# Attention over 16 images: every TensorE product of the steps written as products of 32 output rows, a separate end for the last head pair, the last sums in two parts

## The diff under test

All 128- and 96-row products of the steps are split by a new function into products of 32 output rows, which take 32 columns of the weights each and the same moving data. The sums of a head pair, until now all in the first part of an extra, are done in two parts, the second one product later. The last projection, the last sums and the last four pair sums leave the steps. Behind the steps TensorE now sums the last pair from the quad and the four tiles of the ring, VectorE takes the reciprocals of the sums straight from the bank, and the last projection goes into four banks of its own, started ahead with the parts that are there, ended with three products of the two halves of the heads for each quarter, and stored in four quarters.

```diff
+            def in_groups(to, weights, moving, start, stop):
+                for at in range(0, weights.shape[-1], D):
+                    last = pe.matmul(to[at:at + D, :], weights[:, at:at + D], moving, start=start, stop=stop)
+                return last
...
-                pe.matmul(max_ps[:, bank, :], q_stack[0:STACK, par, h, P * tile:P * (tile + 1)],
+                in_groups(max_ps[:, bank, :], q_stack[0:STACK, par, h, P * tile:P * (tile + 1)],
                           k_stack[0:STACK, par, h, HALF * half:HALF * (half + 1)],
-                          start=True, stop=True).then_inc(max_filled[bank], 1)
+                          True, True).then_inc(max_filled[bank], 1)
...
-                pe.matmul(scores_ps[:, u_bank(s, u), :],
+                in_groups(scores_ps[:, u_bank(s, u), :],
...
-                    pe.matmul(to, hi[:, 0, :], a_hi, start=True, stop=False)
+                    in_groups(to, hi[:, 0, :], a_hi, True, False)
...
-                elif kind == "sums" and part == 0:
-                    pe.wait_ge(pairs_added, READY[-1] * (PAIRS * st.summed(i) + i + 1))
-                    for q in range(QUAD_AT, PAIRS_A_HEAD):
+                elif kind == "sums":
+                    if part == 0:
+                        pe.wait_ge(pairs_added, READY[-1] * (PAIRS * st.summed(i) + i + 1))
+                    for q in ((QUAD_AT,), range(QUAD_AT + 1, PAIRS_A_HEAD))[part]:
...
+            pe.wait_ge(extra_freed, extras)
+            pe.wait_ge(pairs_added, READY[-1] * LAST + READY[QUAD_AT])
+            for n in range(RING + 1):
+                for half in range(HALVES):
+                    for a in range(2):
+                        at, cols = D * (2 * half + a), slice(HALF * half, HALF * (half + 1))
+                        summed = prob_pairs[:, a, QUAD_AT, cols] if n == 0 else probs[:, a, n - 1, cols]
+                        last = pe.matmul(extra_ps[at:at + D, :], ones[:, 0:D], summed, start=(n == 0), stop=(n == RING))
+            last.then_inc(extra_filled, 1)
...
+                product(0, last_bank(i), wp_hi[:, :, o], wp_lo[:, :, o], attn_a_hi[:, n], attn_a_lo[:, n], None)
+            pe.wait_ge(heads_hi_ready, LAST + 1)
+            pe.wait_ge(heads_lo_ready, LAST + 1)
...
+                pe.matmul(last_bank(i), wp_hi[rows, 1, o], heads_hi[rows, :], start=False, stop=False)
+                pe.matmul(last_bank(i), wp_lo[rows, 1, o], heads_hi[rows, :], start=False, stop=False)
+                pe.matmul(last_bank(i), wp_hi[rows, 1, o], heads_lo[rows, :], start=False,
+                          stop=True).then_inc(last_projected, 1)
...
+            act.wait_ge(divided, LAST + 1)
+            act.wait_ge(attn_moved, MOVE * ATTN_MOVES * LAST)
+            nc.scalar.copy(heads_hi[:, :], heads_out[:, :]).then_inc(heads_hi_ready, 1)
...
+                    if st.attend and s % PAIR == 1 and not (k == LAST and q > QUAD_AT):
...
+            nc.vector.reciprocal(inv_sb[:, :], extra_ps[:, :]).then_inc(inverted, 1)
...
+            nc.vector.tensor_tensor(heads_out[:, :], heads_ps[:, :], inv_sb[:, :], ALU.mult).then_inc(divided, 1)
...
+                dve.wait_ge(last_projected, i + 1)
+                nc.vector.scalar_tensor_tensor(out=x_res[:, t, n], in0=last_bank(i), scalar=proj_unscale[0:OM, 0:1],
+                                               in1=x_res[:, t, n], op0=ALU.mult, op1=ALU.add).then_inc(y_ready, 1)
```

More of the change, by code:

```diff
@@ L115 @@
 ATTN_MOVES = 4
+LAST = PAIRS * BATCH - 1
+QUARTERS = 4
 STACK_MOVES = 6
@@ L133, in __init__ @@
         self.tail = 0 <= at - 1 < BATCH
+        self.closing = at == BATCH
         self.qk_slots = {-2: QK_FIRST_SLOTS, -1: QK_SECOND_SLOTS}.get(at, QK_SLOTS)
@@ L152, in extra @@
             return "qk", len(QK_SLOTS) + QK_LATE_SLOTS.index(s)
-        if self.tail and s in PROJ_SLOTS:
+        if self.tail and not self.closing and s in PROJ_SLOTS:
             return "proj", PROJ_SLOTS.index(s)
-        if s in SUMS_SLOTS and (self.tail if SUMS_SLOTS[s] == PAIRS - 1 else self.attend):
+        if s in SUMS_SLOTS and (self.tail and not self.closing if SUMS_SLOTS[s] == PAIRS - 1 else self.attend):
             return "sums", SUMS_SLOTS[s]
@@ L186, in due @@
             return [(self.b, self.parity, at // every)]
-        if at % every == 0 and -SLOTS <= at < 0 and self.tail:
+        if at % every == 0 and -SLOTS <= at < 0 and self.tail and not (self.closing and at == -every):
             return [(self.b - 1, 1 - self.parity, (at + SLOTS) // every)]
@@ L205, in run_steps @@
         extras = st.ordinal(SLOTS)
+    return extras
 def due(count):
@@ L334, in group_norm_attention @@
         y_stored = sem("y_stored")
+        last_projected = sem("last_projected")
+        y_ready = sem("y_ready")
         def qk_bank(st, i):
@@ L340, in qk_bank, with last_bank @@
             return heads_ps[:, :] if i == 1 else (scores_ps[:, i - 2, :] if i < 5 else max_ps[:, 0, :])
+        def last_bank(i):
+            return scores_ps[0:OM, i, :] if i < SCORE_BANKS else max_ps[0:OM, 0, :]
         block = ctx.enter_context(nc.Block())
@@ L491, in step @@
                         load_x(b + 4)
-                    if s == SLOTS - 1 and st.tail:
+                    if s == SLOTS - 1 and st.tail and not st.closing:
                         sp.wait_ge(extra_freed, st.ordinal(PROJ_SLOTS[-1]) + 1)
@@ L497, in _ @@
             run_steps(step)
-            sp.wait_ge(y_stored, MOVE * (BATCH + 1))
+            for i in range(QUARTERS):
+                t, half = divmod(i, 2)
+                n = slice(HALF * half, HALF * (half + 1))
+                sp.wait_ge(y_ready, i + 1)
+                sp.dma_start(out[BATCH - 1, OM * t:OM * (t + 1), n], x_res[:, t, n]).then_inc(y_stored, MOVE)
+            sp.wait_ge(y_stored, MOVE * (BATCH + QUARTERS))
         @block.tensor
@@ L552, in fill @@
                     to = extra_ps[:, C * part:C * (part + 1)]
[L553 to L557, removed]
+                    in_groups(to, xhat_a_hi[:, par, n], w_hi[:, 0, o], True, False)
+                    in_groups(to, xhat_a_hi[:, par, n], w_lo[:, 0, o], False, False)
+                    in_groups(to, xhat_a_lo[:, par, n], w_hi[:, 0, o], False, False)
+                    in_groups(to, xhat_b[:, par, n], w_hi[:, 1, o], False, False)
+                    second = in_groups(to, xhat_b[:, par, n], w_lo[:, 1, o], False, True)
                     last = second if part == 1 else None
@@ L576, in fill @@
                                                  start=(q == QUAD_AT), stop=(q == PAIRS_A_HEAD - 1))
+                    last = last if part == 1 else None
                 if last is not None:
@@ L582, in product @@
                 if part == 0:
-                    pe.matmul(to, hi[:, 0, :], a_hi, start=True, stop=False)
-                    pe.matmul(to, lo[:, 0, :], a_hi, start=False, stop=False)
-                    pe.matmul(to, hi[:, 0, :], a_lo, start=False, stop=False)
-                    return None
-                pe.matmul(to, hi[:, 1, :], b, start=False, stop=False)
-                return pe.matmul(to, lo[:, 1, :], b, start=False, stop=True)
+                    in_groups(to, hi[:, 0, :], a_hi, True, False)
+                    in_groups(to, lo[:, 0, :], a_hi, False, False)
+                    in_groups(to, hi[:, 0, :], a_lo, False, False)
+                    return None
+                in_groups(to, hi[:, 1, :], b, False, False)
+                return in_groups(to, lo[:, 1, :], b, False, True)
             def score(st, s, u):
@@ L599, in score @@
                     pe.wait_ge(probs_ready, g - SCORE_BANKS + 1)
-                pe.matmul(scores_ps[:, u_bank(s, u), :],
+                in_groups(scores_ps[:, u_bank(s, u), :],
                           k_stack[0:SHIFTED, st.parity, h, P * tile:P * (tile + 1)],
                           q_stack[0:SHIFTED, st.parity, h, HALF * half:HALF * (half + 1)],
-                          start=True, stop=True).then_inc(scores_ready, 1)
+                          True, True).then_inc(scores_ready, 1)
             def weigh(b, par, s):
@@ L637, in step @@
                             row_max(st, s, u)
-            run_steps(step)
+            extras = run_steps(step)
+            pe.wait_ge(extra_freed, extras)
[7 more added lines that the diff above has]
+            last.then_inc(extra_filled, 1)
+            for bank in range(MAX_BANKS):
+                pe.wait_ge(max_read[bank], MAX_UNITS * BATCH)
+            pe.wait_ge(attn_moved, MOVE * ATTN_MOVES * LAST)
+            for i in range(QUARTERS):
+                t, half = divmod(i, 2)
+                o, n = slice(OM * t, OM * (t + 1)), slice(HALF * half, HALF * (half + 1))
+                product(0, last_bank(i), wp_hi[:, :, o], wp_lo[:, :, o], attn_a_hi[:, n], attn_a_lo[:, n], None)
+            pe.wait_ge(heads_hi_ready, LAST + 1)
+            pe.wait_ge(heads_lo_ready, LAST + 1)
+            for i in range(QUARTERS):
+                t, half = divmod(i, 2)
```

(30 more changed lines are left out.)

## What the kernel has to compute

```python
def _L0_conv_ref(x, qkv_w, proj_w, proj_b):
    B, C, H, W = x.shape          # 16, 192, 32, 32
    N = H * W
    xt = x.reshape(B, C, N).transpose(0, 2, 1)
    qkv = jnp.einsum('bnc,oc->bno', xt, qkv_w)
    qkv = qkv.reshape(B, N, 3, NUM_HEAD, DIM_HEAD).transpose(2, 0, 3, 1, 4)   # 6 heads of 32
    q, k, v = (qkv[0], qkv[1], qkv[2])
    attn = jnp.einsum('bhnd,bhmd->bhnm', q, k) * SCALE
    attn = jax.nn.softmax(attn, axis=-1)
    out = jnp.einsum('bhnm,bhmd->bhnd', attn, v)
    out = out.transpose(0, 2, 1, 3).reshape(B, N, C)
    out = jnp.einsum('bnc,oc->bno', out, proj_w) + proj_b
    return out.transpose(0, 2, 1).reshape(B, C, H, W)
...
x = x + _L0_conv_ref(_gn(x), L0_conv_qkv_w, L0_conv_proj_w, L0_conv_proj_b)
```

## Where the time went without the edit

| | before |
|---|---|
| time, median of 3 runs | 1589.49 us (1588.39 to 1589.64) |
| time of the profiled execution | 1588.74 us |
| its span | 1586.9 us |
| busy, share of the span | PE 94%, POOL 83%, ACT 75%, DVE 73% |
| busy in 800 to 900 us | PE 99.13, POOL 89.51, ACT 81.23, DVE 78.50 us; clock 1.00 |
| busy in 1560 to 1588 us | PE 9.44, DVE 2.99, ACT 1.67, POOL 2.41 us; clock 0.50 |
| L524 and L600, PE | 1536 products each |
| L615, PE | 3072 instructions (1536 products), 606 ns of one |
| projection result, L921 DVE | 64, 737 ns of one |
| pair sums, L793 POOL | 384, 2358 ns of one; the last four in one run from 1534.84 to 1544.12 us |
| loads of x_res and stores of out, issue to landing | 5.4 us and 4.9 us (median of 16) |

### Profiler output for the unedited kernel

How to read it: one execution, slowest core, us unless ns; L and a number is a source line. 1 busy time by engine, 2 the same in 40 slices (tenths; PEclk the granted TensorE clock), 3 DMA queues, 4 the chain that set the end, 5 groups by cost and what they waited for, 6 DMA issues and landing times.

```text
span 1586.9 us, 24547 instructions
## 1 busy us (share of the span) xinstructions
PE 1494.0 (94%) x8800; PEld 515.2 (32%) x8800; DVE 1165.1 (73%) x2022; ACT 1197.4 (75%) x2001; POOL 1318.7 (83%) x645
## 2 busy tenths in 40 slices
PE   3799999999999999999999999999999999999972
PEld 1233333333333333333333333333333333333220
DVE  4887877887787788778778877877887787877600
ACT  2277887978788797878879787887978787776850
POOL 4168988989899898989989898998989898888980
PEclk9799999999999999999999999999999999999995
DMA  3422161604325161522526152252515033241112
GB/s 102 80 38 65 42 108 36 120 23 104 58 61 108 50 105 37 100 49 65 104 54 104 44 93 45 71 99 54 108 42 93 17 82 61 55 83 39 35 48 60
DMA packets 86106, 108.87 MB, mean 69 GB/s; under 512 B 38240, under 2 KB 50912, under 8 KB 85984
## 3 DMA queue, kind: packets, MB, share of 16 engines
q1 hardware_dynamic: 85984, 107.30, 32.5%
HBM read 42.98 MB, written 13.15 MB: 35 GB/s over the span
## 4 chain that ended last, share of the span: by engine, by line
PE 68%; ACT 9%; DMA 8%; POOL 5%; SPq 4%; DVE 3%; issue 3%; POOLq 0%; DVEq 0%; ACTq 0%
PE heads_ps L615 17%; PE max_ps L524 16%; PE scores_ps L600 15%; PE extra_ps L574 6%; DMA sums_spread<-sums_sb 6%; ACT probs L729 5%; PE extra_ps L583 3%; POOL prob_pairs L793 3%; SPq L416 2%; PE extra_ps L587 2%; PE extra_ps L588 2%; PE extra_ps L585 2%; PE extra_ps L584 2%; POOL prob_pairs L799 1%; ACT xhat_a_hi L692 1%
## 5 line engine op out<-in xcount | busy, mean ns | idle before, releaser
L892 DVE TENSOR_REDUCE half_max<-max_ps 128x1 f32<-128x512 f32 x1536 | 984.3, 684 | 283.2 <-PE max_ps L524 272.8
L729 ACT ACTIVATE probs<-scores_ps,exp_scale 128x512 f32<-128x512 f32 x1536 | 974.7, 698 | 283.8 <-PE scores_ps L600 273.7
L793 POOL TENSOR_TENSOR prob_pairs<-probs 128x1024 f32<-128x1024 f32 x384 | 896.1, 2358 | 164.6 <-ACT probs L729 164.0
L524 PE MATMUL max_ps<-k_stack,q_stack 96*128 96x512 f16 x1536 | 588.7, 384 | 9.6 <-DVE half_max L892 4.8
L600 PE MATMUL scores_ps<-q_stack,k_stack 98*128 98x512 f16 x1536 | 582.5, 381 | 9.3 <-ACT probs L729 7.5
L615 PE MATMUL heads_ps<-probs,v_sb 128*32 128x512 f32 x3072 | 410.0, 606 | 1.7 <-ACT probs L729 0.8
L524 PEld LDWEIGHTS max_ps<-k_stack,q_stack 96*128 96x128 f16 x1536 | 150.4, 98 | 279.9 <-issue 105.9
L799 POOL TENSOR_TENSOR prob_pairs<-prob_pairs 128x1024 f32<-128x1024 f32 x96 | 224.1, 2355 | 0.0
L600 PEld LDWEIGHTS scores_ps<-q_stack,k_stack 98*128 98x128 f16 x1536 | 150.3, 98 | 180.1 <-ACT probs L729 39.6
L574 PE MATMUL extra_ps<-prob_pairs,ones 128*32 128x512 f32 x1152 | 134.3, 599 | 5.8 <-POOL prob_pairs L793 5.8
L615 PEld LDWEIGHTS heads_ps<-probs,v_sb 128*32 128x32 f32 x3072 | 61.0, 108 | 151.7 <-issue 130.2
(11 more groups left out here) (118 smaller groups left out, 926.1 us busy)
## 6 DMA issues: line engine op xcount, KB each, us to landing
q_stack<-qk_hi SPq DMA_DIRECT2D x96, 128.0 KB, 4.2
k_stack<-qk_hi SPq DMA_DIRECT2D x96, 128.0 KB, 5.7
inv_sb<-inv_rows SPq DMA_DIRECT2D x48, 256.0 KB
x_res<-x SPq DMA_DIRECT2D x16, 768.0 KB, 5.4
out<-x_res SPq DMA_DIRECT2D x16, 768.0 KB, 4.9
x_sb<-x SPq DMA_DIRECT2D x16, 512.0 KB, 6.6
x_sb<-x SPq DMA_DIRECT2D x32, 256.0 KB, 7.9
q_stack<-qk_lo SPq DMA_DIRECT2D x48, 128.0 KB, 4.4
```

Of the source, the lines that this page charges most:

```text
L524: pe.matmul(max_ps[:, bank, :], q_stack[0:STACK, par, h, P * tile:P * (tile + 1)], k_stack[0:STACK, par, h, HALF * half:HALF * (half + 1)] ...
L729: nc.scalar.activation(probs[:, a, s % RING, HALF * half:HALF * (half + 1)], scores_ps[:, u_bank(s, u), :], ACT.Exp, scale=exp_scale[:, 0: ...
L793: nc.gpsimd.tensor_tensor(prob_pairs[:, a, q, :], probs[:, a, (s - 1) % RING, :], probs[:, a, s % RING, :], ALU.add).then_inc(pairs_added, 1)
L892: nc.vector.tensor_reduce(half_max[:, a, tile, half:half + 1], max_ps[:, bank, :], AX_X, ALU.max).then_inc(max_read[bank], 1)
```

## Timing with the edit

New time over old: 0.9636, so faster.

| | before | after |
|---|---|---|
| time, median | 1588.94 us (1588.12 to 1589.64, 4 runs) | 1531.28 us (1528.46 to 1533.18, 4 runs) |
| ratio | | 0.9636, 95% interval 0.9619 to 0.9653 |
| span of the profiled execution | 1586.9 us | 1528.9 us |

The account below looks back on a forecast made before the run. The prediction took TensorE to bound the steps, and DMA round trips and a half-clock TensorE the end. From 1589.5 us it took 64 for the steps and 23 for the end: 1502 us, 8 times in 10 between 1465 and 1572.

Parts of the forecast that it names:

- The price of changing width: Steps: changing the array between 128- and 32-row products costs about 0.24 us a slot, 92 us in 384 slots.
- The side-by-side run of four f16 pieces: Steps: four f16 products of 32 rows run side by side, so a 128-row product still takes about 0.22 us.
- issuing four times the instructions: Steps: 5 ns taken back in each of some 4,600 products, 23 us.
- the slower kernel that it feared: Steps: issue-bound groups take 0.26 us for 0.22, costing 184 us; kernel ends about 1658 us; slower given 0.15.
- What the steps would keep: Steps: 64 us left of the 92 after 23 us for issue and some 5 us for GpSimd.
- a GpSimd close to full: Steps: GpSimd, busy 89.51 of 100 us, comes close to full; some 5 us taken back.
- the transposes: Steps: named as the exception where changes of the array do not fall away; no size given.
- The split sums: Steps: sums of a head pair in two parts, said to hardly count; no time booked.
- The end: Behind the steps: x_res loads earlier, last store at about 1559 instead of 1582.15, 23 us less.

## Review

### Why the prediction came out as it did

**The main cause, in numbers.** The kernel is 57.7 us faster, and kernels with its parts add up to that. The new end alone took 1564.13 us where the kernel before took 1588.56 beside it, 24.4 us less. With the products cut into groups of 32 rows as well it took 1546.20, 17.9 less, and with the split sums on top 1531.28, 14.9 less. The groups alone, with the old end and whole sums, won 15.2 us (1573.34).

**The price of changing width: right.** The prediction read from the gaps between products that going from 128-row to 32-row products and back costs 0.24 us in every slot, 92 us in all. The trace after has 218 ns where 309 stood and 860 where 998 stood, 88 us in 384 slots. That it is the width that costs was shown by pieces of 64 rows beside value products of 32: two pieces took the same 0.22 us, the gaps were 0.32 and 0.99 us again, and the kernel took 1595.11 us. The Trainium skill, TensorEngine Tiling (Array Packing), section Tiling Modes, says that changing the tiling mode drains the engine. The trace agrees, with 0.09 us on the way in and 0.14 on the way back.

**The side-by-side run of four f16 pieces: right, and cheaper than said.** The prediction took off 23 us for issuing four times the instructions, an estimate for which it had no row. Nothing of it was there: 218 ns from product to product before and after. So the slower kernel that it feared, with groups bound by their issue at 1658 us, did not come about.

**What the steps would keep: the step that failed.** The prediction left 64 us for the steps, 92 less 23 for issue and 5 for a GpSimd close to full. Until the last value product the changed kernel won 31.7 us, and without the split sums, with groups and new end, it won 17.9 us over the end alone. Two things were mis-sized. The first is the transposes. The prediction named them as an exception and still counted their slots: their product of 16 rows keeps both changes of width, such a slot won 0.02 us instead of 0.23, and three in each of 16 steps make some 10 us. The second and larger is what the other engines and the transfers hold back, for which 5 us were booked: TensorE's idle time in the steps alone went from 20.0 to 46.8 us, and waits shorter than the modelled ends of the matmuls do not show in it.

In the stretch from slot 3 to slot 14 of a step ScalarE was busy 39.42 of 41.63 us before. Windows over that stretch and the rest of one step in the kernel before (us, PE, PEld, DVE, ACT, POOL busy, clock, DMA share, GB/s), and over slots 4 to 9 of the same step:

```profile
735.61:777.24 41.63, 41.30 (x254) 14.75 (x253) 33.66 (x57) 39.42 (x67) 39.23 (x19) 1.00 0.61 115
777.24:827.91 50.67, 49.81 (x298) 17.07 (x297) 38.59 (x69) 35.16 (x61) 42.51 (x22) 1.00 0.14 39
739.55:761.28 21.73, 21.40 (x131) 7.79 (x130) 19.47 (x34) 21.25 (x37) 21.23 (x10) 1.00 0.40 89
```

The same three in the changed kernel:

```profile
718.17:758.74 40.57, 39.53 (x671) 17.52 (x666) 33.59 (x57) 38.84 (x66) 39.17 (x18) 1.00 0.61 119
758.74:807.13 48.39, 47.55 (x713) 23.01 (x709) 38.85 (x70) 35.93 (x61) 43.11 (x23) 1.00 0.15 42
721.90:743.42 21.52, 20.48 (x367) 8.95 (x362) 19.35 (x35) 21.20 (x37) 21.15 (x10) 1.00 0.40 87
```

In the first stretch TensorE has 11 value products, 2.5 us to win by the gaps, and 1.1 us was won. ScalarE and GpSimd had 2.2 and 2.4 us of room, but not evenly: in slots 4 to 9 ScalarE was idle for 0.5 us only, and there 0.2 us was won where the gaps held 1.4. The prediction used averages of 100 us, 81.23 for ScalarE and 89.51 for GpSimd, which mix this full stretch with the emptier one behind it. In the second stretch, with 13 value products, the room was there, and 2.3 us of 3.0 are won in this step. In others a stall eats them: in the next step of the same trace the second stretch took 51.79 us. That ScalarE sets the pace of slots 4 to 9 is read from these windows; no run made it faster. Why slot 23 takes 3.03 us for 2.85, with VectorE busy without a gap in both, stays open.

**That stall, shown by a run.** The small reciprocal of the first pair's sums in a step waits for a DMA that takes 9 to 11 us from issue to landing in most steps of both kernels, where the other pairs' takes 1.9; the stretch's DMAs move 115 to 119 GB/s. The faster TensorE reaches the wait earlier. With the reciprocal one slot later in VectorE's order the changed kernel took 1521.86 us, about 10 us less, and the kernel before 1583.73, 5.0 less. So about 5 us of the lost gain hang on this one wait. The other growing waits (for exponentials 7.5 to 12.4 us, for the shift rows' DMA 1.6 to 6.9, for the extras' one bank 2.1 to 7.1) are read from the trace alone and were not isolated.

**The split sums: wrong.** "Hardly count" was said of them, and they are worth 14.9 us. It is the sums of every head pair inside the steps that are split, 47 times; the last pair's are not. The prediction looked at what they cost TensorE, which is nothing, and not at what the 2.75 us block of sums withholds from the others: with the sums in one part again, ScalarE waited 252.3 us for score products and not 186.1. In the changed kernel it waits 40.8 us for the sums' products instead, so 25.4 us less in all.

**The end: right in size, wrong in path.** 23 us were predicted, on a path from the load of x_res through the bias additions and the split to the last store. The end alone won 24.4 us, and in the traces the stretch behind the last value product went from 48.4 to 22.1. But the load of x_res did not hold the old end: x_res had landed by 1556.3 and was first read at 1571.8, and what went is the sums' way by DRAM (inv_sb landed at 1562.1) with the four projections in a row behind it. Nor is it the last wait of the new one. There the moves of the heads of the pair before, queued behind the load, land at 1518.2 and release TensorE's projection, which ends 1.5 us after the parts that wait for x_res are ready. That the sum agrees to 1.4 us is in part luck. Splitting the store also counted: four quarters landed 2.4 us after the end of the last issue, one store 4.4.

So 87 us were forecast and 57.7 came, inside the range. The price of a change of width was read rightly and the end came out in size, but the share of the first that survives was wrong. Two errors also offset others: 23 us were taken off for an issue cost that was not there, and the split sums, booked at nothing, gave 14.9 us. Without these two the forecast for the steps would have been 87 us, and the cut products would have given the 17.9 us above.

### What to carry to other kernels

Where TensorE goes between products of different width, read the start-to-start gap on both sides of the change. If all products can be cut to the narrowest width that occurs, the gaps go. The cut pieces cost nothing here, at 512 columns (0.22 us a product) and at 192 (0.08 us), and a product that keeps another width, as the transposes do, keeps its gaps. Then don't book the sum of the gaps: take the other engines' idle time in each stretch of the loop, not in the mean, as the bound on what is kept. A long block of products that feeds nobody can be worth cutting even when it costs the busiest engine nothing.

Where pieces run beside each other, measure a slot at the pieces that start last. After two projections' products in a row the piece for output rows 96 to 127 of a value product started 0.42 us before the other three (866.62 and 867.04 us). From first piece to first piece a slot with a projection seems to win 0.48 us (3.95 to 3.47), but from the others on it wins 0.26 (3.95 to 3.70), and the head start is gone at the next transpose.

### What the runs showed of the hardware

A stall of TensorE costs twice. Right after the stall in the changed kernel the granted clock fell to its lower level, 1.2 GHz, in these windows:

```profile
848.00:852.00 4.00, 1.46 (x31) 0.45 (x27) 1.14 (x5) 1.50 (x3) 4.00 (x4) 1.00 0.26 70
852.10:855.50 3.40, 3.40 (x59) 1.86 (x51) 2.42 (x5) 1.69 (x3) 2.10 (x1) 0.51 0.22 51
```

TensorE was busy 1.46 of 4.00 us and then ran at half speed, 0.43 us from one product to the next. By the clock's records such a stretch came 0 times in the steps before the change, 8 times with the groups alone, 7 with groups, new end and whole sums, and 3 with the sums split, each worth up to 1.7 us. The 4 fewer are up to 7 of the 14.9 us of the split sums; that part was not separated.

Pieces of one product can start beside pieces of another, and ahead of the program's order. At 860.52 us the three pieces of a projection's product start, and at 860.54 the last piece of a row maxima's product that stands three products behind it in the program; the two products between start at 860.74 and 860.95. The other three pieces of the row maxima start at 861.17, and VectorE begins to read their bank at 861.61, so the last piece's signal did not come ahead of them.

One execution took 3766.68 us, among three of about 1520 of the same kernel, and had its products 0.62 us apart. The granted clock of 1.00 that its rows show says nothing of it, as its trace holds no record of the clock at all; the cause stays open.
